# A graph network's edge layers: f32 rows added by the vector engine, one-hots by slice, 10 or 11 fetched columns in turn

### Which function is being tuned?

```python
def _egnn_conv(x, src, dst, edge_attr, W_msg, W_edge, W_root, b):
    msg = x[src] @ W_msg + edge_attr @ W_edge
    agg = jax.ops.segment_max(msg, dst, num_segments=x.shape[0])
    agg = jnp.where(jnp.isneginf(agg), 0.0, agg)
    return agg + x @ W_root + b
c1 = leaky_relu(_egnn_conv(X, src, dst, edge_attr, W1_msg, W1_edge, W1_root, b1))
c2 = leaky_relu(_egnn_conv(c1, src, dst, edge_attr, W2_msg, W2_edge, W2_root, b2))
```

### Which lines change?

The table goes to DRAM as f32 rows (384 bytes) in place of two fp16 halves side by side (also 384 bytes). The fetched rows are no longer multiplied by an identity on TensorE; VectorE adds the PSUM sum to them (`add_rows`, four times a chunk), and the scan reads fetched columns from SBUF and picked ones from PSUM. A one-hot instruction compares the slots of all picked columns with one number (a table slice j), so there are 25 in a chunk of 640 or 768 elements; before there were 16, of 768 to 1664 elements, with two tensor operands. TensorE works slice by slice instead of column by column, and a slice is rebuilt as soon as TensorE is through with it. Even chunks fetch 10 columns and pick 6, odd ones fetch 11 and pick 5. The loads of attributes and sources have two buffers each. Splitting the table into halves is now a step of its own, after the f32 table.

```diff
-FETCHES = (3, 2, 3, 3)
+FETCHES = ((3, 2, 3, 2), (3, 2, 3, 3))
...
-        y_d = [nc.dram_tensor(f"y_d{n}", [P * J, 2 * D], F16, kind="Internal").ap() for n in range(2)]
+        y_d = [nc.dram_tensor(f"y_d{n}", [P * J, D], F32, kind="Internal").ap() for n in range(2)]
...
@@ gpsimd
                         for q in range(NQ):
-                            pool.wait_ge(s_msg, it * (2 * NQ) + (n * NCH * NQ + z * NQ + q + 1))
+                            pool.wait_ge(s_scan, it * (2 * CH) + (SCANNED + n * T + (z - 2) * CH + (q + 1) * Q))
 
                             pool.sem_inc(s_turn, 1)
-                            for i in range(FETCHES[q]):
+                            for i in range(FETCHES[z][q]):
...
@@ tensor
-                        for q in range(NQ):
-                            f = FETCHES[q]
-                            for i in range(f, Q):
-                                a = FIRST_PICK[q] + i - f
-                                pe.wait_ge(s_pick, it * (2 * PICKS) + ((n * NCH + z) * PICKS + a + 1))
-                                for j in range(J):
-                                    for k in range(2):
-                                        pe.matmul(bank[q][:, i * D:(i + 1) * D], pick[:, a, j, :], parts[:, j, k, :],
-                                                  start=False, stop=False)
-                            pe.wait_ge(s_gat[z][q], it * (16 * f) + 16 * f * (n * (NCH // 2) + 1))
-                            for k in range(2):
-                                mm = pe.matmul(bank[q][:, 0:f * D], ident16,
-                                               gathered[:, z, FIRST_ROW[q]:FIRST_ROW[q] + f, k * D:(k + 1) * D],
-                                               start=False, stop=(k == 1))
-                            mm.then_inc(s_msg, 1)
+                        for j in range(J):
+                            pe.wait_ge(s_pick, it * (2 * J) + ((n * NCH + z) * J + j + 1))
+                            for a, t in enumerate(PICKED[z]):
+                                q, i = divmod(t, Q)
+                                for k in range(2):
+                                    mm = pe.matmul(bank[q][:, i * D:(i + 1) * D], pick[:, j, a, :], parts[:, j, k, :],
+                                                   start=False, stop=(j == J - 1 and k == 1 and i == Q - 1))
+                            mm.then_inc(s_free, 1)
...
@@ vector
-                return dve.tensor_tensor(
-                    pick[:, a, first:last, :],
-                    own_slot[:, z, a, :].unsqueeze(1).to_broadcast([P, last - first, P]),
-                    slot_id[:, first:last, :], ALU.is_equal)
+            def one_hots(z, j):
+
+                picks = len(PICKED[z])
+                return dve.tensor_scalar(pick[:, j, 0:picks, :].rearrange("p a e -> p (a e)"),
+                                         own_slot[:, z, 0:picks, :].rearrange("p a e -> p (a e)"), float(j), None,
+                                         ALU.is_equal).then_inc(s_pick, 1)
+
+            def add_rows(n, it, z, q):
+                f = FETCHES[z][q]
+                rows = gathered[:, z, FIRST_ROW[z][q]:FIRST_ROW[z][q] + f, :].rearrange("p r d -> p (r d)")
+                dve.wait_ge(s_gat[z][q], it * (16 * f) + 16 * f * (n * (NCH // 2) + 1))
+                dve.tensor_tensor(rows, PS[4 * z + q][:, 0:f * D], rows, ALU.add).then_inc(s_sum2, 1)
...
+            def chunk(n, it, z, ahead):
+
+
+                def next_slice(j):
+                    dve.wait_ge(s_free, it * (2 * J) + ((n * NCH + z + 1) * J + j + 1))
+                    one_hots(z, j)
+
+                slices = range(J) if ahead else []
+                if ahead:
+                    dve.wait_ge(s_own, it * 2 + (n * NCH + z + 3))
+                dve.wait_ge(s_free, it * (2 * J) + (n * NCH + z + 1) * J)
+                add_rows(n, it, z, 0)
+                for t in range(CH):
+                    q = t // Q
+                    if t % Q == 0:
+                        if q + 1 < NQ:
+                            add_rows(n, it, z, q + 1)
+                        if q % 2 == 0:
+
+                            dve.wait_ge(s_run[q // 2], it * 32 + 16 * (n * NCH + z + 1))
+                        dve.wait_ge(s_sum2, it * (2 * NQ) + ((n * NCH + z) * NQ + q + 1))
+                    scan_step(n, it, z, t)
+                    for j in slices[t * SLICES // CH:(t + 1) * SLICES // CH]:
+                        next_slice(j)
+                for j in slices[SLICES:]:
+                    next_slice(j)
...
+            def low_part(n, g):
+                dve.wait_ge(s_high2, NG * n + g + 1)
+                dve.tensor_tensor(group(parts, g)[:, :, 1, :], group(G, g), group(parts, g)[:, :, 0, :], ALU.subtract
+                                  ).then_inc(s_parts, 1)
```

More of the change, by code:

```diff
@@ L30 @@
 HALF = CH // 2
-FETCHES = (3, 2, 3, 3)
[L32 to L36, removed]
+FETCHES = ((3, 2, 3, 2), (3, 2, 3, 3))
+ROWS = max(sum(f) for f in FETCHES)
+FIRST_ROW = [[sum(fetches[:q]) for q in range(NQ)] for fetches in FETCHES]
+PICKED = [[q * Q + i for q, f in enumerate(fetches) for i in range(f, Q)] for fetches in FETCHES]
+PICKS = max(len(p) for p in PICKED)
+PICKED_ROWS = [len(p) * P for p in PICKED]
+PAIR_ROWS = sum(PICKED_ROWS)
 SCANNED = 2 * CH
-LENT = 13125
+SLICES = 20
+LENT = 16705
 BIG = 3.0e38
@@ L152, in gnn_kernel @@
         more_col = X32[:, 16 * P:17 * P]
[L154 removed]
         agg = HL32.rearrange("p (j d) -> p j d", d=D)
[L157 removed]
+        parts = HL[:, :, :].rearrange("p j (k d) -> p j k d", k=2)
         o = 0
@@ L170, in lent_columns @@
             return lent[:, lent_used[0] - columns:lent_used[0]]
-        pick = lent_columns(PICKS * J * P // 2).bitcast(F16).rearrange("p (a j e) -> p a j e", a=PICKS, j=J)
-        slot_id = lent_columns(J * P // 2).bitcast(F16).rearrange("p (j e) -> p j e", j=J)
+        pick = lent_columns(PICKS * J * P // 2).bitcast(F16).rearrange("p (j a e) -> p j a e", a=PICKS, j=J)
         running = lent_columns(CH * D).rearrange("p (t d) -> p t d", d=D)
         own_slot = lent_columns(PICKS * P).bitcast(F16).rearrange("p (z a e) -> p z a e", z=2, a=PICKS)
-        src_row = lent_columns(PICKS * P).bitcast(I32)
-        attr = lent_columns(Q * P)
-        ident16 = lent_columns(P // 2).bitcast(F16)
+        src_row = lent_columns(2 * PICKS * P).bitcast(I32).rearrange("p (z e) -> p z e", z=2)
+        attr = lent_columns(2 * Q * P).rearrange("p (z e) -> p z e", z=2)
+        gathered = lent_columns(2 * ROWS * D).rearrange("p (z r d) -> p z r d", z=2, r=ROWS)
         all_ones = lent_columns(P)
@@ L247, in gnn_kernel @@
         s_gat = [[sem(f"gathered{z}{q}") for q in range(NQ)] for z in range(2)]
-        s_attr = sem("attr_loaded")
+        s_attr = [sem(f"attr_loaded{z}") for z in range(2)]
         s_amul = sem("attr_multiplied")
         s_wsc = sem("attr_weights_scaled")
-        s_src_row = sem("source_rows_broadcast")
+        s_src_row = [sem(f"source_rows_broadcast{z}") for z in range(2)]
         s_zero = sem("zero_rows_set")
@@ L259, in gnn_kernel @@
         s_table = sem("table_scale_ready")
-        s_msg = sem("messages_ready")
+        s_sum2 = sem("gathered_rows_summed")
+        s_high2 = sem("part_high_halves_ready")
+        s_table_a = sem("table_rows_scaled_by_scalar")
+        s_table_v = sem("table_rows_scaled_by_vector")
         s_scan = sem("scanned")
@@ L269, in gnn_kernel @@
         s_pickc = sem("pick_constants_ready")
-        s_part1 = sem("table_high_halves_ready")
+        s_root1 = sem("root_terms_copied")
         s_parts = sem("parts_ready")
         s_own = sem("own_slots_ready")
-        s_pick = sem("pick_ready")
+        s_pick = sem("pick_slices_ready")
+        s_free = sem("pick_slices_multiplied")
         s_cross = sem("crossing_ready")
@@ L356, in _, with load_attr, load_src @@
             sp.dma_start(lent_d, lent).then_inc(s_lent, 16)
[L358 to L363, removed]
+            def load_attr(z, row):
+                sp.dma_start(attr[:, z, :], ea[row, :]).then_inc(s_attr[z], 16)
+            def load_src(z, columns):
+                sp.dma_start(src_row[:, z, 0:PICKED_ROWS[z]],
+                             src_t[columns].unsqueeze(0).to_broadcast([P, PICKED_ROWS[z]])).then_inc(s_src_row[z], 16)
             for n in range(2):
@@ L370, in _ @@
                     else:
-                        sp.wait_ge(s_parts, g + 1)
+                        if g < 3:
+                            sp.wait_ge(s_table_a, g + 1)
+                        else:
+                            sp.wait_ge(s_table_v, g - 2)
                     sp.dma_start(y_d[n].rearrange("(p j) d -> p j d", j=J)[:, g * GR:(g + 1) * GR, :],
-                                 group(parts, g).rearrange("p j k d -> p j (k d)")).then_inc(s_y, 16)
+                                 group(G, g)).then_inc(s_y, 16)
                     if n == 0 and g == 2:
                         sp.wait_ge(s_pickc, 1)
[L377 to L380, removed]
```

(113 more changed lines are left out.)

23 lines of the change are left out of this document (8 added, 15 removed).

### What did one profiled run look like?

The page is one execution under the profiler, slowest core; times in us unless marked ns, Lnnn a source line. Parts: engine busy times, 40 slices in busy tenths (PEclk is TensorE's granted clock), DMA queues, the critical chain, the costliest instruction groups (busy, mean ns, idle before and its releaser), DMA issues.

```text
span 1506.8 us, 49118 instructions
## 1 busy us (share of the span) xinstructions
PE 1217.7 (81%) x20221; PEld 1146.5 (76%) x20221; DVE 1069.6 (71%) x2491; ACT 243.9 (16%) x545; POOL 714.3 (47%) x674
## 2 busy tenths in 40 slices
PE   1089989868989888998479898999899339879898
PEld 0078889658879788888368888888788339879898
DVE  7699735559888988889328888788888684663322
ACT  0477541320000000000130000000000010000201
POOL 4400000037777777777547777777777540000000
PEclk9999989959999999999659999999999769999999
DMA  5300050014444444434223444444443440000000
GB/s 131 102 2 1 10 213 8 30 51 127 129 119 134 118 136 117 136 113 133 60 70 110 119 134 119 134 119 131 123 133 110 140 147 2 2 1 1 1 8 27
DMA packets 58800, 131.88 MB, mean 88 GB/s; under 512 B 16636, under 2 KB 19181, under 8 KB 57709
## 3 DMA queue, kind: packets, MB, share of 16 engines
q1 hardware_dynamic: 36860, 94.01, 18.3%
q0 software_dynamic: 21872, 36.91, 11.7%
HBM read 78.65 MB, written 52.21 MB: 87 GB/s over the span
## 4 chain that ended last, share of the span: by engine, by line
POOL 33%; PE 29%; issue 15%; DVE 11%; DMA 9%; ACT 1%; POOLq 1%; SPq 0%; DVEq 0%; ACTq 0%
POOL HL L442 31%; PE psall L616 17%; DMA HL<-y_d,idx_ring 7%; PE psall L652 4%; DVE X L1165 3%; DVE X L1164 3%; PE psall L683 2%; POOL A L442 2%; PE psall L633 2%; PE psall L547 1%; PE psall L687 1%; DVE G L920 1%; DMA A<-dst_rows,weights 1%; ACT XT L774 1%; PE psall L558 1%
## 5 line engine op out<-in xcount | busy, mean ns | idle before, releaser
L442 POOL DMA_INDIRECT HL<-y_d,idx_ring x572 | 622.1, 1088 | 226.3 <-issue 224.2
L683 PE MATMUL psall<-G,A 128*128 128x96 f16 x13000 | 617.9, 211 | 0.0
L683 PEld LDWEIGHTS psall<-G,A 128*128 128x128 f16 x13000 | 601.4, 101 | 10.9 <-issue 1.2
L967 DVE TENSOR_TENSOR A<-A 128x768 f16<-128x768 f16 (+3 forms) x837 | 566.9, 678 | 0.0
L986 DVE SCALAR_TENSOR_TENSOR A<-A,reset,psall 128x96 f32<-128x96 f32 x832 | 253.3, 304 | 117.8 <-PE psall L687 110.1
L616 PE MATMUL psall<-HL,A 128*128 128x192 f16 x3125 | 268.3, 250 | 56.1 <-DMA A<-lent_d 40.6
L616 PEld LDWEIGHTS psall<-HL,A 128*128 128x128 f16 x3125 | 266.7, 139 | 57.0 <-DMA A<-lent_d 40.9
L951 DVE TENSOR_REDUCE G<-psall 128x96 f32<-128x192 f32 x125 | 43.4, 356 | 163.8 <-PE psall L616 162.8
L687 PE MATMUL psall<-HL,A 128*128 128x288 f16 (+1 forms) x416 | 82.5, 280 | 85.1 <-DMA HL<-y_d,idx_ring 83.1
L801 ACT ACTIVATE idx_ring<-src_i 128x16 int32 (+1 forms) x54 | 11.5, 215 | 758.3 <-DMA HL<-y_d,idx_ring 758.3
L687 PEld LDWEIGHTS psall<-HL,A 128*128 128x128 f16 x416 | 26.3, 98 | 99.7 <-DMA HL<-y_d,idx_ring 98.0
(11 more groups left out here) (190 smaller groups left out, 695.7 us busy)
## 6 DMA issues: line engine op xcount, KB each, us to landing
run_d<-A SPq DMA_DIRECT2D x104, 384.0 KB
A<-in_src_t SPq DMA_DIRECT2D x54, 320.0 KB
A<-in_edge_attr SPq DMA_DIRECT2D x53, 256.0 KB
HL<-y_d,idx_ring POOLq DMA_INDIRECT x572
lent_d<-A SPq DMA_DIRECT2D x1, 6562.5 KB, 22.3
A<-lent_d SPq DMA_DIRECT2D x5, 1312.5 KB, 5.7
X<-in_x SPq DMA_DIRECT2D x2, 1200.0 KB, 6.1
y_d<-G SPq DMA_DIRECT2D x10, 240.0 KB, 2.0
```

Of the source, the lines that this page charges most:

```text
L442: return pool.indirect_dma_start(out=dest, out_offset=None, in_=table, in_offset=bass.IndirectOffsetOnAxis(ap=index, axis=0))
L683: pe.matmul(bank[q][:, i * D:(i + 1) * D], pick[:, a, j, :], parts[:, j, k, :], start=False, stop=False)
L967: return dve.tensor_tensor(pick[:, a, first:last, :], own_slot[:, z, a, :].unsqueeze(1).to_broadcast([P, last - first, P]), slot_id[:, fir ...
```

### How long did it take before?

| | |
|---|---|
| median of 3 runs | 1512.51 us (1510.73 to 1516.15) |
| profiled execution, its own time and its span | 1508.66 us, 1506.8 us |
| busy share: PE, DVE, ACT, POOL | 81%, 71%, 16%, 47% |
| chain of waits, by line | POOL fetch L442 31%, PE L616 17%, landing of those fetches 7% |
| window 395 to 755 us (360 us, mostly edge layer 1): PE, DVE, POOL busy | 300.61, 291.11, 271.28 us |
| window 860 to 1220 us (360 us, mostly edge layer 2): PE, DVE, POOL busy | 292.11, 301.12, 272.17 us |
| granted TensorE clock in those windows | 0.93, 0.90 |

### What did the forecast say?

GpSimd's issuing of fetches was taken to bound the edge layers. 1512.5 us less 36 us for 26 fetches and 4 us for the layers' tails gave about 1473 us, range 1448 to 1512 us.

### Faster or slower?

Faster: a run takes 6.5% less time than it did.

The changed kernel takes 1415.84 us (median of 4 runs, 1411.36 to 1416.52) where the kernel before takes 1512.11 us beside it. The ratio is 0.9353, with a 95% interval of 0.9327 to 0.9379: 96 us less. The profiled execution took 1416.3 us, its span is 1414.5 us.

What follows compares the result with a forecast made beforehand.

Steps and rivals of the forecast that it cites:

- What sets the pace: Edge layers: GpSimd issues fetches one after another, 1.39 us each with the gap, 15.3 us a chunk; TensorE's share is less.
- At 1.39 us each that is 36 us, if nothing else becomes the limit: Edge layers: each fetch taken out saves 1.39 us, 36 us in all, provided no other engine becomes the limit.
- fetches that stretch: Edge layers, lesser risk: fetches took 0.94 to 1.86 us and may lengthen, as VectorE's scan now reads two SBUF tensors.
- The fetches less: Edge layers: one fetch out of every second chunk, 26 in all, saves 36 us.
- The forecast's check of TensorE: Edge-layer chunks: 275 products at 44 ns and attributes average 13.3 us, fitting the new 14.6 us pace of 10.5 fetches.
- The one-hots' own cost: VectorE in edge layers: f16 one-operand one-hots take about 0.33 us for 704 elements, 25 slices 8 us a chunk.
- VectorE's time in a chunk: Edge layers: one-hots 8 us, scan 5 us, adds about 2 us, some 3 us overlapped: about 12 us, which fits.
- The rival of 0.54 us: Edge layers: 25 one-hots at 0.54 us make VectorE some 16.5 us a chunk, kernel about 1575 us; slower overall given 0.16.
- The ends: Around edge layers: table splitting costs a few us, earlier f32 store may offset it, both counted as nothing; tails save some.
- a layer's tail without one-hots: End of each edge layer: the scan's tail carries no one-hots any more, saving some 2 us a layer.

### Why was the prediction wrong?

The forecast was 1473 us, 39 us less than before; it came out at 1415.84 us, 96 us less. The direction was right, the size too small by more than half.

**What sets the pace: right for the kernel before.** The forecast said that GpSimd's issuing of fetches sets it, at 1.39 us from one to the next. GpSimd never idled over 0.32 us between two fetches of a layer. With nothing changed but what VectorE's one-hots read (one tensor in place of two, so that the picked rows are not the edges' own), 572 fetches still, the kernel went from 1510.6 to 1440.9 us, since the fetches then came 1.28 us apart.

**The step that failed: "At 1.39 us each that is 36 us, if nothing else becomes the limit".** The forecast took the pace of a fetch as fixed and counted only the 26 fetches less. But the 1.39 us was not GpSimd's own: 327 of its 572 fetches took over 1.0 us, while the others took 0.94 us, and the mean was 1088 ns. A fetch was long when it began while a one-hot had over 0.18 us still to run: 325 of 328 such fetches took over 1.0 us, and 2 of the other 244. The change cut VectorE's one-hots from 566.9 to 430.2 us in all, and with them the mean fetch from 1088 to 992 ns and the pace from 1.39 to 1.31 and 1.28 us in the two layers. That is the main cause of the outcome: in the kernel before, the one-operand one-hots alone gave 70 of the 96 us (1440.9 us). The cause is their shorter time and not their form: as soon as a second one-operand instruction was put beside each, to fill the time again, the fetch was back at 1092 ns and the kernel at 1515.8 us; and two-operand one-hots cut in halves gave 1100 ns and 1518.8 us. The forecast named fetches that stretch as a risk and did not turn the thought round, though it quoted 0.94 to 1.86 us as the span of their durations.

The Trainium skill, "SBUF — State Buffer", section "Who interferes with whom", says that a VectorE instruction in a two-port mode and a GpSimd instruction shut each other out for a whole instruction. The traces agree that a fetch waits for the end of the one-hot that it meets; they do not show in which mode an instruction runs. The Trainium skill's same page, section "A bandwidth-pool intuition that's wrong (but worth ruling out)", has a DMA issued from GpSimd blocked until VectorE's end and some 115 ns. With the second one-operand instruction put beside each, 281 of 314 long fetches end 0.08 to 0.18 us behind a one-hot; in the kernel before only 164 of 327 do, while 326 end 0.80 to 0.86 us behind one, so that figure alone does not describe them. The Trainium skill's section "Who interferes with whom" also says that a VectorE instruction with two SBUF inputs is in conflict with a GpSimd instruction that reads SBUF, and not with one that only writes it. Here two-operand one-hots held the issue of indirect fetches up as one-operand ones did; whether this issue reads SBUF, where its indices lie, no run here tells.

**The fetches less: 36 us forecast, 22 us measured.** With 11 fetches again in every chunk the changed kernel takes 1437.95 us. 26 fetches at its pace of 1.28 us would be 33 us. But where six columns are picked the one-hots are longer (373 ns against 340 ns), and a fetch takes 992 ns on average with the alternation and 978 ns without: 14 ns on each of 546 fetches give 8 us back. From the first to the last fetch the two layers are 26 us shorter; the last 4 us are lost before, between and behind the layers, where the profiled executions of the two kernels differ by 4.8 us. The forecast's check of TensorE, 13.3 us a chunk on average against 14.6 us for the fetches, left room for this; with faster fetches it is nearly used up, as a chunk with six picked columns takes TensorE 13.93 us. With 10 fetches in every chunk TensorE runs through without a pause and the kernel takes 1435.84 us: more of the same loses.

**The one-hots' own cost: near enough.** 0.33 us was forecast for 704 elements, without a row to work it out from; 340 ns at 640 and 373 ns at 768 were measured. For VectorE's time in a chunk the forecast said 12 us; 255.9 busy us of the 305 from 395 to 700 us are 11.4 us of a chunk of 13.6 us. The rival of 0.54 us, which would have ended at 1575 us, did not come: but with the two-operand form in the new order the kernel did take 1571.4 us (one run), so that the gain hung on this one number.

**The ends: small, as said.** Up to the first edge layer -2.9 us, between the layers +2.0 us, behind the second +1.4 us. For a layer's tail without one-hots the forecast took off 2 us a layer; from the start of the last fetch to the start of the carry scan it was 7.8 and 6.8 us before and 6.4 and 6.3 us after, 2 us less in all. The f32 rows, adds on VectorE, slice order and double buffers together: 3 us, the difference between the old kernel with one-operand one-hots (1440.9 us) and the changed one with 11 fetches (1438.0 us), within their spread.

### What carries over to other kernels?

When GpSimd issues the DMAs that set the pace, look at the spread of their durations, not only at the mean: a floor of 0.94 us and a mean of 1.09 us are a reason to see which instructions of other engines run when a long one begins, and at what distance behind their ends it ends. If it is one kind, less time in that kind pays even though its engine is not the limit. Cutting such an instruction in two did not help here; less of its time did. And once two engines come out level, a share of work that alternates from chunk to chunk can beat either whole number, as 10.5 fetches did here against 10 and 11 by 20 and 22 us.

### What did the hardware show that was not expected?

A fetch can be held up for a whole row of instructions. At the start of edge layer 1 of the kernel after VectorE makes 25 one-hots back to back, and the first fetch falls among them (timeline):

```profile
317.21 6.81 DVE L986 TENSOR_SCALAR A<-A 128x768 f16<-128x768 f16 x25
...
319.10 5.76 POOL L455 DMA_INDIRECT A<-y_d,idx_ring  x1 [35.22 <-issue]
```

It took 5.76 us in place of 0.94 us and ended 0.84 us behind the last of them (317.21 + 6.81), the common distance of the kernel before: it was not let in between any two. With two-operand one-hots in the same kernel 42 of the 50 fetches that began in a run of seven, over 1 us before its end, were held to the end of the run (timeline of that kernel):

```profile
508.82 3.37 DVE L988 TENSOR_TENSOR A<-A 128x768 f16<-128x768 f16 x7
...
509.11 3.90 POOL L456 DMA_INDIRECT A<-y_d,idx_ring  x1 [0.30 <-issue]
```

This one ended at 513.01, again 0.82 us behind the last of the seven. But a row of one-hots does not always hold a fetch to its end: in the kernel after, 34 fetches began so in runs of seven and none was held so, and with two-operand one-hots the fetches that began in the first layer's runs of 25 took 0.95 to 1.13 us. What makes the difference is open. Where VectorE waits for TensorE between its one-hots, fetches do get through: at the start of edge layer 2 of the kernel after fetches take 0.94 and 0.95 us with one-hots among them.

```profile
740.82 0.33 DVE L986 TENSOR_SCALAR A<-A 128x640 f16<-128x640 f16 x1 [3.61 <-PE psall L691]
741.62 0.95 POOL L455 DMA_INDIRECT A<-y_d,idx_ring  x1 [0.30 <-issue]
741.68 0.33 DVE L986 TENSOR_SCALAR A<-A 128x640 f16<-128x640 f16 x1 [0.53 <-PE psall L691]
742.64 0.33 DVE L986 TENSOR_SCALAR A<-A 128x640 f16<-128x640 f16 x1 [0.63 <-PE psall L691]
```
